# Filler matmuls on an idle TensorE ahead of the first products of an attention and expert kernel

### Which function is being tuned?

```python
x = L0_attn_x                                   # (8, 1024, 256)
x = x + layernorm(attn(layernorm(x), W1, b1, W2, b2))
x = x + layernorm(ffn(layernorm(x), gate_w, expert_bias, w_gate, w_up, w_down, shared_...))

attn: y = x @ W1 + b1                           # q, k, v of 16 heads, 16 wide
      w = softmax(causal(q @ k.T / 4)); return (w @ v) @ W2 + b2
ffn:  scores = sigmoid(x @ gate_w.T); top 8 of 16 experts by scores + expert_bias
      y = sum over experts of combine * (silu(x @ wg.T) * (x @ wu.T)) @ wd.T
      return y + shared expert
```

### What does the change do?

TensorE's stream gets a helper that issues matmuls of f32 ones by f32 ones, both read from `v`, into bank 7. Each is complete in itself (start and stop) and nothing reads the result. Six of 512 columns are issued as soon as `v` holds its ones, six more once x of tile 0 has landed, both ahead of the wait for the identity, and two between the transposes of tile 0 and the waits for xT_lo. The kernel issues 14 more matmuls; no other engine's stream changes. Since 512 columns are more than the 272 that the heads use, the moving operand is the flattened view of `v`.

```diff
             @block.tensor
             def _(pe):
+                def turn(columns, count):
+
+                    for _ in range(count):
+                        pe.matmul(po[:, 0:columns], vs[:, 0, 0:P], vs[:, 0, 0:columns] if columns <= H * VW else
+                                  vs[:].rearrange("p b n -> p (b n)")[:, 0:columns], start=True, stop=True)
+
+                pe.wait_ge(s_vones, 1)
+                turn(TILE, 6)
+                pe.wait_ge(s_x[0], 16)
+                turn(TILE, 6)
                 pe.wait_ge(s_id, 16)
...
                 transposes(0, n_x, ps_x, s_xT)
+                turn(TILE, 2)
                 pe.wait_ge(s_w1l, 1)
                 pe.wait_ge(s_xl, KC)
                 qk_product(0, ps[:, 2])
```

### Where does the old version spend its time?

How to read it: one execution, slowest core, us unless ns; L and a number is a source line. 1 busy time by engine, 2 the same in 40 slices (tenths; PEclk the granted TensorE clock), 3 DMA queues, 4 the chain that set the end, 5 groups by cost and what they waited for, 6 DMA issues and landing times.

```text
span 544.2 us, 7804 instructions; the slowest of 8 cores (541.2 to 544.2 us)
## 1 busy us (share of the span) xinstructions
PE 492.4 (90%) x2940; PEld 391.2 (72%) x2940; DVE 356.8 (66%) x714; ACT 201.4 (37%) x365; POOL 176.1 (32%) x199
## 2 busy tenths in 40 slices
PE   0579984999899989999999999999999999999992
PEld 0459664476676745469878888888888888888881
DVE  1557982458986594445949766656667566676666
ACT  2542131655456367832413232322323223222233
POOL 1997000112211150221304883245532355310002
PEclk9989996999999999999999999999999999999997
DMA  7038893300200010300000311111011110000002
GB/s 178 10 88 168 193 125 46 120 3 4 61 4 3 2 59 4 118 2 1 2 0 2 116 59 59 58 59 59 4 56 59 59 59 0 1 2 0 1 0 77
DMA packets 13916, 26.13 MB, mean 48 GB/s; under 512 B 5388, under 2 KB 8088, under 8 KB 13880
## 3 DMA queue, kind: packets, MB, share of 16 engines
q1 hardware_dynamic: 13192, 24.65, 17.9%
q10 hardware_dynamic: 432, 0.92, 0.7%
q0 software_dynamic: 256, 0.08, 0.4%
HBM read 21.14 MB, written 4.19 MB: 47 GB/s over the span
## 4 chain that ended last, share of the span: by engine, by line
PE 78%; DVE 8%; DMA 6%; ACT 3%; issue 2%; SPq 2%; POOL 1%; ACTq 0%; POOLq 0%
PE banks L274 56%; PE banks L1076 12%; PE banks L1173 6%; DMA k_stack<-qk_scratch 4%; PE banks L1078 2%; DVE max L853 2%; DMA x<-in_x 2%; ACT probs L985 1%; PE banks L1054 1%; SPq L530 1%; PE banks L1026 1%; DVE probs L799 1%; ACT normed L317 1%; DVE norm_x_stats L744 0%; SPq L564 0%
## 5 line engine op out<-in xcount | busy, mean ns | idle before, releaser
L274 PE MATMUL banks<-xT_hi,k_stack 128*128 128x512 f32 x544 | 176.6, 396 | 1.1 <-issue 0.8
L274 PEld LDWEIGHTS banks<-xT_hi,k_stack 128*128 128x128 f32 x544 | 102.3, 188 | 24.7 <-issue 1.7
L853 DVE TENSOR_REDUCE max<-banks 128x1 f32<-128x512 f32 (+3 forms) x160 | 93.6, 626 | 40.2 <-PE banks L1078 29.9
L985 ACT ACTIVATE probs<-banks 128x512 f32<-128x512 f32 (+2 forms) x160 | 82.3, 559 | 85.8 <-PE banks L1078 70.7
L274 PE MATMUL banks<-xT_lo,k_stack 128*128 128x512 f32 x272 | 107.5, 395 | 0.0
L274 PEld LDWEIGHTS banks<-k_stack 128*128 128x128 f32 x816 | 101.9, 190 | 4.3 <-DVE k_stack L783 0.9
L274 PE MATMUL banks<-k_stack 128*128 128x256 f32 x816 | 103.2, 282 | 0.8 <-DVE k_stack L783 0.7
L1007 ACT ACTIVATE probs<-banks 128x512 f32<-128x512 f32 x68 | 40.5, 598 | 162.4 <-PE banks L274 162.3
L777 DVE SCALAR_TENSOR_TENSOR probs<-probs,banks 128x512 f32<-128x512 f32 x68 | 46.7, 687 | 81.8 <-ACT probs L1007 81.7
L643 POOL TENSOR_TENSOR k_stack<-w_stage,one 128x512 fp32r<-128x512 f32 x39 | 44.7, 1146 | 114.1 <-PE banks L274 114.1
L1076 PE MATMUL banks<-k_stack,q_stack 128*128 128x512 f32 (+2 forms) x192 | 68.0, 399 | 11.1 <-DMA k_stack<-qk_scratch 9.0
(11 more groups left out here) (117 smaller groups left out, 456.8 us busy)
## 6 DMA issues: line engine op xcount, KB each, us to landing
w_stage<-in_w SPq DMA_DIRECT2D x17, 768.0 KB, 4.4
q_stack<-qk_scratch SPq DMA_DIRECT2D x12, 128.0 KB, 6.9
k_stack<-qk_scratch SPq DMA_DIRECT2D x6, 256.0 KB, 17.1
x<-in_x SPq DMA_DIRECT2D x2, 512.0 KB, 11.1
qk_scratch<-qk_hi SPq DMA_DIRECT2D x4, 256.0 KB, 6.3
qk_scratch<-qk_lo SPq DMA_DIRECT2D x4, 256.0 KB, 6.4
out<-x SPq DMA_DIRECT2D x4, 256.0 KB, 2.3
w_stage<-in_w ACTq DMA_DIRECT2D x1, 768.0 KB, 8.2
```

The lines of the kernel that those rows point to most:

```text
L274: last = pe.matmul(out, a(c), b(c), start=(c == 0 and n == 0), stop=(c == chunks - 1 and n == 2))
L853: dve.tensor_reduce(m[:, par[0]:par[-1] + 1, pr, i % SUB], heads(step, par, 0, seen(n, i, part)), AX.X, ALU.max).then_inc(s_mx, 1)
L985: act.activation(pt[:, key % PROBS, 2 * pr + par[0]:2 * pr + par[-1] + 1, 0:w], heads(step, par, wide - w, wide), ACT.Exp, scale=float(DH) ...
```

### What were the times without the change?

| | |
|---|---|
| time, median of 3 runs | 547.19 us (547.01 to 547.76) |
| the profiled execution's own time | 547.12 us |
| its spans, core by core | 541.6, 542.6, 543.2, 541.9, 544.2, 541.2, 541.5, 543.9 us |
| TensorE busy (slowest core, core 4) | 492.4 us, 90% |
| VectorE, ScalarE, GpSimd busy | 356.8, 201.4, 176.1 us |
| mean granted TensorE clock, cores 0 to 7 | 0.978 to 0.982 |

### What was predicted before the run?

TensorE was taken to bound 78% of the span, idle or at the low clock in the opening. 547.12 - 0.3 (transposes) - 2.1 (first burst) - 1.6 (second) + 1.6 (given back) = 544.7; 544.8 by issue times, range 543.0 to 546.8.

### Did it help?

About level: a run takes 0.44% less time than it did.

The change made the kernel faster by 0.4%: 544.71 us in the median of 20 runs against 547.52 of the kernel before beside it, ratio 0.9956, 95% interval 0.9942 to 0.9969. The prediction said 544.8. In some executions the cores of one die or of both run at a lower granted clock and the time is 3 to 10% longer; medians here include them, while ratios, clocks and spans leave them out. By the ratio the gain is 2.4 us, where the prediction had 2.3. The profiled execution took 545.05 us, and its slowest core is now core 0 with 543.1 us from first to last instruction.

A forecast was written before the change was run, and what follows sets the result against it.

The forecast's parts named there:

- The first six end between 9.5 and 11.1, and cost nothing: Fillers issued once v holds ones: hidden, since nothing of TensorE is due before 17.18 us; low clock for 3 to 6 us.
- The second six end at 16.3 and are hidden even where x is early: Fillers after x lands: where x is early they end up to 1.1 us after the first normed block, still hidden.
- Transposes at the high clock, gain 0.3: First transposes, token tile 0: they and their pipeline end near 18.95 us, not at 19.27, a gain of 0.3 us.
- First burst 5.12 to 3.04, gain 2.1; second burst 2.3 earlier: Twelve products of token tile 0 shorten from 5.12 to 3.04 us; those of tile 1 start at 27.0 us, 2.3 earlier.
- Second burst at 3.04 if the clock holds, 3.9 us in all: Twelve products of tile 1 shorten from 4.61 to 3.04 us, gain 1.6; place_stacks starts at 30.1 instead of 33.96.
- One low stretch gives back 1.6 us, in the two waits that aren't filled: Ahead of the second burst or behind place_stacks the clock can fall for about 3.4 us; one such stretch costs 1.6 us.
- The slowest core issues at 55.5: SyncE's issue after the row maxima, on the slowest of eight cores: 55.5 instead of 57.75 us, gain 2.3.
- 2.96 us around the span, as before: Time outside the slowest core's span: the profiled execution took 547.12 us, core 4's span 544.2, so 2.96 lie around it.
- The rival of the falling clock over the transposes: Clock falls between second six and pair, products start 1.0 us later; 545 to 547, about 546.1 us; chance 0.13.
- Absorbed later: Rival: stores and stack loads set the end of this stage whatever TensorE does; 547.1 us; chance 0.08.
- Too short: Rival: fillers of 0.25 us end by 13.7, leave 3.5 us idle, first burst runs low as now; 547.1 us; chance 0.09.
- Slower: Rival: fillers run at 1.2 GHz throughout, products start at 28.5 instead of 21.35 us, +7.1, 554.3 us; chance 0.06.

The follow-up runs named there:

- the repeated run: The changed kernel itself, unaltered, profiled and timed again beside three other kernels and the kernel before: 544.11 us, ratio 0.9936.

### Why was the prediction right, point by point?

- *A filler takes 0.87 us.* Right: six take 5.42 us to their last record's end at the high clock, and each has two records of 593 ns.
- *The first six end between 9.5 and 11.1, and cost nothing.* Right (10.3 on core 0). They only serve the second six: alone they left the first products at 4.2 to 5.3 us.
- *The second six end at 16.3 and are hidden even where x is early.* In the profile of the changed kernel they were hidden: the first products start 4.67 us behind the first normed block on all cores (4.92 before). It failed by a little on some cores of the repeated run, where it cost up to 0.6 us.
- *Transposes at the high clock, gain 0.3.* It was 0.25 (4.92 to 4.67).
- *First burst 5.12 to 3.04, gain 2.1; second burst 2.3 earlier.* Right: 2.99, and the second burst starts 10.5 us behind the first normed block instead of 12.9, 2.4 earlier.
- *Second burst at 3.04 if the clock holds, 3.9 us in all.* Right: from the first normed block to `place_stacks` it was 17.5 us on core 4 before; it became 13.5 on cores 1, 5 and 6 and 15.1 on the five others, where the clock did not hold. Cores 0, 3 and 5 had been at 15.4 to 15.8 before, since their second burst already ran high, so the 1.6 us of the second burst isn't a gain for every core.
- *One low stretch gives back 1.6 us, in the two waits that aren't filled.* Right in place and nearly in price, 1.5 us. Filling either wait took away the stretch behind it and left the other on some cores, and filling both left 37.4 us on all cores but one (37.6); the forecast for it was 36.7 counted from the transposes, which start 0.74 behind the first normed block. How often a core draws a stretch was a guess in the prediction: in 16 profiled cores nine had the one in the second burst and four the one behind `place_stacks`. The third place, at 59 to 64 us on four of them, the prediction didn't have.
- *The slowest core issues at 55.5.* Mis-sized in this execution: 56.58 on core 0, the slowest, and 56.91 on core 2, whose x landed last. Both drew both stretches, where the prediction took one.
- *2.96 us around the span, as before.* This term was held fixed without a reason and measured 1.95. With a slowest span 1.2 us longer than the forecast implies (543.1 against 544.2 - 2.3 = 541.9), the two errors nearly cancel. That this one execution (545.05) comes within 0.25 us of 544.8 is partly luck. Over 20 runs the median (544.71) and the gain (2.4 by the ratio, against 2.3) agree with the forecast.
- *The rival of the falling clock over the transposes* fell. The Trainium skill's statement that transposes don't count as busy ("TensorE: Matmul & The Clock Gate", Part 4) isn't borne out here for f32 transposes: 64 of them in place of fillers left the first burst at 3.0 us on all cores.
- *Absorbed later* fell with the chain: on the slowest core the issue came 1.2 us earlier and the stack load landed 1.0 us earlier (68.59 + 19.97 to 67.44 + 20.16). *Too short* fell with the filler's 0.9 us.
- *Slower* needs late fillers: ten in place of six, 3.5 us more, ate the 2.4 us of gain. Ones by ones do lift the clock: within the first six fillers the records go from 1223 to 593 ns.

### What carries over to other kernels?

Filler matmuls pay by the clock at which the next real matmuls run, so they have to reach up to those matmuls: put them in the last wait before a dense stretch, and check each later wait, since a clock kept in one place can fall in the next and give 1.5 us back. Fit them to the shortest wait of any core, as late ones cost one for one. With eight cores the slowest one is the metric: a gain that each core draws by chance shows only in part, and filling the two remaining waits took it from a ratio of 0.9936 to 0.9908 side by side, with intervals that just touch, and to 0.9931 when it was repeated.

### What did the runs show of the hardware?

- A mere 0.9 us of wait behind the 5.7 us of `place_stacks`, whose matmuls have 64 rows, was enough for the clock to fall to 1.2 GHz on four of 16 cores of the changed kernel. Behind the products of 128 rows a wait of 2.0 us, with 0.9 us of transposes ahead of it, let it fall on nine of the 16 and not on the others. Neither fall came on any core where the wait was filled. Whether the rows matter wasn't tried.
- f32 transposes lifted the clock on their own: on a core whose clock had fallen 48 of them took 7.10 us (5.43 at the high level), and the next 16 took 1.91, as on the core that had stayed high.
- The clock in the profile isn't recorded before the first change of level: the kernel before shows 1.00 while its products stand 0.43 us apart.
- x lands at 8.8 us on one core and at 11.1 on another of the same execution, not on the same cores each time, and between cores whose clock behaves alike this difference reaches SyncE's issue undiminished. Behind it the order can change: the stack load lands 29.9 to 32.7 us after the issue of the maxima, on one core 34.2.
